# Mask bias and scaling of the running maximum on ScalarE, the old maximum as a column of one VectorE reduction, decays issued ahead of exponentials

### What is the reference?

```python
def _L0_xattn_ref(hidden_states_query, hidden_states_key, attention_mask, Wq, bq, Wk, bk, Wv, bv):
    q = _split_heads(hidden_states_query @ Wq.T + bq)
    k = _split_heads(hidden_states_key @ Wk.T + bk)
    v = _split_heads(hidden_states_key @ Wv.T + bv)
    scores = jnp.einsum('bhqd,bhkd->bhqk', q * scale, k)
    scores = scores + ((1.0 - attention_mask) * -10000.0)[:, None, :, :]
    probs = jax.nn.softmax(scores, axis=-1)
    ctx = jnp.einsum('bhqk,bhkd->bhqd', probs, v)
```

### What was edited?

The old maximum lives in `tile_max`, as column 3 or 0 beside the two halves' columns 1 and 2, so one reduction over neighbouring columns gives the new running maximum. ScalarE scales and shifts it into the bf16 tile that TensorE turns (`max_out`). ScalarE also makes the mask's bias, in tiles 4 and 5 between its copies and its first exponential. In the second attention the decays are issued ahead of the two exponentials of their tile (in the first they keep their place behind the copies; in its last tiles, where VectorE adds all the bias, they too go ahead). GpSimd's ternary pieces move from all tiles of blocks 1 to 9 to tiles 1 to 6 of blocks 1 to 10 and some around them. Some VectorE additions that prepare the second attention move from block 3 to block 11, and the row copy of the last, short block comes one tile after its chain.

```diff
-        tile_max = sb("tile_max", [P, H, 2])
-        block_max = sb("block_max", [P, H])
+        tile_max = sb("tile_max", [P, H, 4])
...
-        TERN_AT = tuple(range(GT))
+        TERN_AT = [(0, t) for t in range(3, 7)] + [(m, t) for m in range(1, 11) for t in range(1, 7)] + [(11, 2)] * 4 + [(11, 3)] * 4
...
         def run_max(m):
-            return max_of_head[m % 2][:, :]
+            return tile_max[:, :, (3, 0)[m % 2]:(3, 0)[m % 2] + 1]
...
         def rowed(m, t):
-            return stage(m, SPLIT) if is_split(m) and t == SPLIT - 1 else stage(m + 1) if t == ROWS_AT and m % NG + 1 < NG else None
-
+            if is_split(m) and t == SPLIT - 1:
+                return stage(m, SPLIT)
+            if m % NG + 1 == NG:
+                return None
+            return stage(m + 1) if t == (ROWS_AT if size(m + 1) == GT else LONE_FROM + 1) else None
...
-        BIAS_AT = 3
+        BIAS_AT = NG - 2
...
+            def max_out(s):
+                act.wait_ge(sig("max_chain"), s + 1)
+                need("max_turned", s - 1)
+                if s < NG:
+                    nc.scalar.activation(max_of_head[s % 2][:, :], run_max(s).rearrange("p h o -> p (h o)"), ACT.Identity,
+                                         scale=1 / MASK_SCALE, bias=mask_shift).then_inc(sig("max_set"), 1)
+                else:
+                    nc.scalar.copy(max_of_head[s % 2][:, :], run_max(s).rearrange("p h o -> p (h o)")).then_inc(sig("max_set"), 1)
+
+            def mask_bias(m, part):
+                b = m % 2
+                act.wait_ge(sig(f"mask_t_loaded{b}"), m // 2 * 16 + 16)
+                t = mask_t[b][:, half_cols(m, part)]
+                nc.scalar.activation(t, t, ACT.Identity, scale=1 / MASK_SCALE, bias=mask_shift).then_inc(sig("bias_t"), 1)
...
                         if l == 0 and lone(m, t):
+                            decays_out(m, t)
                             exp_in_place(m, t, 1)
                             exp_in_place(m, t, 0)
                             lent_out(m, t)
+                            chained_out(m, t)
                             projected(m, t)
                         elif l == 0:
                             copy_second(T)
                             if T == 0:
                                 abs_sum(2)
+                            decays_out(m, t)
                             lent_out(m, t)
+                            if m + 2 < NG and t in (4, 5):
+                                mask_bias(m + 1, t - 4)
                             exp_in_place(m, t, 0)
+                            chained_out(m, t)
                             projected(m, t)
                             exp_in_place(m, t, 1)
                         else:
+                            decays_out(m, t)
                             exp_scores(m, t, int(lone(m, t)))
                             exp_scores(m, t, 1 - int(lone(m, t)))
                             lent_out(m, t)
+                            chained_out(m, t)
                             projected(m, t)
...
-            def chain(m):
-                c = sig("max_chain")
-                of, first = block_of(m)
+            def chain(s):
+                of, first = block_of(s)
                 one = first or halves(of) == 1
                 dve.wait_ge(sig("max_free"), maxima0(of) + (H if one else 2 * H))
-                ins = v.tensor_reduce(block_max[:, :], tile_max[:, :, 0:1] if one else tile_max[:, :, :], AX_X, ALU.max)
-                if m < NG:
-                    link(ins)
-                    ins = v.scalar_tensor_tensor(out=block_max[:, :], in0=block_max[:, :], scalar=1 / MASK_SCALE,
-                                                 in1=mask_shift.to_broadcast([P, H]), op0=ALU.mult, op1=ALU.add)
-                ins.then_inc(c, 1)
-                dve.wait_ge(c, 2 * m + 1)
-                need("max_turned", m - 1)
-                v.tensor_tensor(run_max(m), block_max[:, :], run_max(m - 1), ALU.max).then_inc(c, 1)
-                dve.wait_ge(c, 2 * m + 2)
+                need("max_set", s - 1)
+                cols = (slice(0, 2) if one else slice(0, 3), slice(1, 4, 2) if one else slice(1, 4))[s % 2]
+                v.tensor_reduce(run_max(s), tile_max[:, :, cols], AX_X, ALU.max).then_inc(sig("max_chain"), 1)
+                dve.wait_ge(sig("max_chain"), s + 1)
...
-            def mask_bias(m, part):
-                b = m % 2
-                dve.wait_ge(sig(f"mask_t_loaded{b}"), m // 2 * 16 + 16)
-                t = mask_t[b][:, half_cols(m, part)]
-                v.scalar_tensor_tensor(out=t, in0=t, scalar=10000.0, in1=mask_shift.to_broadcast([P, HALF]),
-                                       op0=ALU.mult, op1=ALU.add).then_inc(sig("bias_t"), 1)
...
             def turn_max(m, bank):
-                pe.wait_ge(sig("max_chain"), 2 * m + 2)
+                pe.wait_ge(sig("max_set"), m + 1)
```

More of the change, by code:

```diff
@@ L146, in perceiver @@
         PIECES = 2 * FF // PIECE
-        TERN_AT = tuple(range(GT))
+        TERN_AT = [(0, t) for t in range(3, 7)] + [(m, t) for m in range(1, 11) for t in range(1, 7)] + [(11, 2)] * 4 + [(11, 3)] * 4
+        assert len(TERN_AT) == 9 * PIECES
         def prob(T, half):
@@ L604, in _ @@
                         high(m + 1, 1)
-                    if 0 < m <= 9 and t in TERN_AT:
-                        ternary(GT * (m - 1) + TERN_AT.index(t))
                     if t == 3 and m + 2 < BLOCKS and m + 2 not in (NG, NG + 1):
@@ L612, in _ @@
                         max_change(rowed(m, t))
+                    for i in range(len(TERN_AT)):
+                        if TERN_AT[i] == (m, t):
+                            ternary(i)
                     if TAPS_AT <= m < TAPS_AT + FC // 2 and t in (1, 3, 5):
@@ L740, in lent_out, with decays_out, chained_out @@
             def lent_out(m, t):
+                if rowed(m, t):
+                    rows_out(rowed(m, t), turn_bank(m, t))
+            def decays_out(m, t):
                 if decayed_in(m, t):
                     decay_out(stage(m, t))
-                if rowed(m, t):
-                    rows_out(rowed(m, t), turn_bank(m, t))
+            def chained_out(m, t):
+                if chained(m, t):
+                    max_out(chained(m, t))
             def projected(m, t):
@@ L783, in _ @@
                             abs_sum(u - 7)
+                max_out(NG * l)
                 rows_out(NG * l)
@@ L982, in maximum @@
                 if j == 0:
-                    need("max_chain", 2 * stage(m))
+                    need("max_chain", stage(m))
                 dve.wait_ge(sig("max_ready"), J + 1)
@@ L989, in maximum @@
                     ins = v.tensor_tensor_reduce(unread[:, j % 2, 0:width(m)], max_bank(m, j)[:, 0:width(m)], mask_n[m % 2][:, half_cols(m, half)],
-                                                 1.0, -3e38, ALU.add, ALU.max, tile_max[:, h, half:half + 1])
+                                                 1.0, -3e38, ALU.add, ALU.max, tile_max[:, h, 1 + half:2 + half])
                 else:
-                    ins = v.tensor_reduce(tile_max[:, h, half:half + 1], max_bank(m, j)[:, 0:width(m)], AX_X, ALU.max)
+                    ins = v.tensor_reduce(tile_max[:, h, 1 + half:2 + half], max_bank(m, j)[:, 0:width(m)], AX_X, ALU.max)
                 ins.then_inc(sig("max_free"), 1)
@@ L998, in pair_maximum @@
                 if i == 0:
-                    need("max_chain", 2 * stage(m))
+                    need("max_chain", stage(m))
                 dve.wait_ge(sig("max_ready"), maxima0(m) + 2 * i + 2)
-                v.tensor_reduce(tile_max[:, :, half].rearrange("p (c g z) -> p c g z", c=DC, z=2)[:, c, g:g + 2, zz],
+                v.tensor_reduce(tile_max[:, :, 1 + half].rearrange("p (c g z) -> p c g z", c=DC, z=2)[:, c, g:g + 2, zz],
                                 pair_bank(i)[:, :, 0:HALF], AX_X, ALU.max).then_inc(sig("max_free"), 2)
-            def chain(m):
-                c = sig("max_chain")
-                of, first = block_of(m)
+            def chain(s):
+                of, first = block_of(s)
                 one = first or halves(of) == 1
                 dve.wait_ge(sig("max_free"), maxima0(of) + (H if one else 2 * H))
-                ins = v.tensor_reduce(block_max[:, :], tile_max[:, :, 0:1] if one else tile_max[:, :, :], AX_X, ALU.max)
-                if m < NG:
-                    link(ins)
-                    ins = v.scalar_tensor_tensor(out=block_max[:, :], in0=block_max[:, :], scalar=1 / MASK_SCALE,
-                                                 in1=mask_shift.to_broadcast([P, H]), op0=ALU.mult, op1=ALU.add)
-                ins.then_inc(c, 1)
-                dve.wait_ge(c, 2 * m + 1)
-                need("max_turned", m - 1)
-                v.tensor_tensor(run_max(m), block_max[:, :], run_max(m - 1), ALU.max).then_inc(c, 1)
-                dve.wait_ge(c, 2 * m + 2)
+                need("max_set", s - 1)
```

(7 more changed lines are left out.)

### Where does the old version spend its time?

How to read it: one execution, slowest core, us unless ns; L and a number is a source line. 1 busy time by engine, 2 the same in 40 slices (tenths; PEclk the granted TensorE clock), 3 DMA queues, 4 the chain that set the end, 5 groups by cost and what they waited for, 6 DMA issues and landing times.

```text
span 1008.0 us, 37248 instructions
## 1 busy us (share of the span) xinstructions
PE 938.2 (93%) x16290; PEld 575.7 (57%) x16291; DVE 737.4 (73%) x1594; ACT 684.1 (68%) x953; POOL 407.5 (40%) x365
## 2 busy tenths in 40 slices
PE   8899999999999999997887789999999999999877
PEld 3355555555555655555563455656656666566666
DVE  5798999999999899885447766556555666556566
ACT  2678878888887888876563456566666666665753
POOL 4258988899889988750100010011101001110010
PEclk9999999999999999999999899999999999999999
DMA  8402201211220210123005001011001101000000
GB/s 336 146 21 84 86 24 64 86 36 53 86 84 5 86 55 8 65 96 125 1 12 198 1 2 45 2 44 45 20 26 45 44 3 44 13 3 3 3 1 6
DMA packets 14994, 53.08 MB, mean 53 GB/s; under 512 B 4336, under 2 KB 5744, under 8 KB 10992
## 3 DMA queue, kind: packets, MB, share of 16 engines
q1 hardware_dynamic: 14832, 50.70, 14.4%
HBM read 50.56 MB, written 0.13 MB: 50 GB/s over the span
## 4 chain that ended last, share of the span: by engine, by line
PE 64%; DVE 16%; issue 12%; ACT 6%; DMA 1%; SPq 0%; DVEq 0%; ACTq 0%; POOLq 0%
PE ps_proj L1374 14%; PE ps_out L1471 13%; PE ps_scores L1450 11%; PE ps_proj L1389 8%; PE ps_max L1396 7%; DVE unread L989 4%; PE ps_scores L1446 3%; DVE tile_max L992 2%; ACT probs L738 2%; ACT decay L707 2%; DVE probs L1057 1%; DVE probs L1075 1%; DVE masks L1066 1%; DVE tile_max L989 1%; DVE ps_out L1040 1%
## 5 line engine op out<-in xcount | busy, mean ns | idle before, releaser
L992 DVE TENSOR_REDUCE tile_max<-ps_max 128x1 f32<-128x512 f32 (+1 forms) x293 | 188.3, 674 | 124.6 <-PE ps_max L1396 122.0
L580 POOL TENSOR_TENSOR probs<-probs,masks 128x512 f32<-128x512 f32 x180 | 227.5, 1286 | 69.4 <-ACT probs L724 68.8
L732 ACT ACTIVATE probs<-probs 128x1024 f32<-128x1024 f32 x196 | 207.0, 1056 | 71.6 <-DVE probs L1057 56.4
L738 ACT ACTIVATE probs<-ps_scores 128x1024 f32<-128x1024 f32 x192 | 186.3, 1021 | 86.2 <-PE ps_scores L1450 86.1
L1450 PE MATMUL ps_scores<-q_pad,k_full 32*128 32x256 f32 x3072 | 236.0, 376 | 0.0
L1471 PE MATMUL ps_out<-probs,values 128*32 128x128 f32 x6272 | 216.6, 277 | 4.8 <-DVE ps_out L1040 2.8
L989 DVE CUSTOM_DVE_ANT_0 unread<-ps_max,masks 128x512 bf16<-128x512 f32 (+1 forms) x293 | 189.8, 674 | 34.9 <-PE ps_max L1396 33.4
L1450 PEld LDWEIGHTS ps_scores<-q_pad,k_full 32*128 32x128 f32 x3072 | 189.1, 186 | 8.5
L1471 PEld LDWEIGHTS ps_out<-probs,values 128*32 128x32 f32 x6272 | 159.2, 110 | 57.6 <-issue 51.4
L1396 PE MATMUL ps_max<-k_high,q_high 32*128 32x512 bf16 (+1 forms) x590 | 155.9, 382 | 32.4 <-DVE tile_max L992 15.4
L1374 PE MATMUL ps_proj<-wv,ctx_t 128*32 128x256 f32 x2752 | 164.9, 380 | 0.0
(11 more groups left out here) (302 smaller groups left out, 858.7 us busy)
## 6 DMA issues: line engine op xcount, KB each, us to landing
ctx_t<-in_ctx_t SPq DMA_DIRECT2D x23, 1024.0 KB, 5.9
masks<-in_mask_n SPq DMA_DIRECT2D x12, 512.0 KB, 3.6
masks<-in_mask_t SPq DMA_DIRECT2D x12, 512.0 KB, 4.0
room_w<-in_L_attn_f_w SPq DMA_DIRECT2D x2, 1024.0 KB, 9.0
room_w<-in_L_ffn_w SPq DMA_DIRECT2D x2, 1024.0 KB, 7.4
ctx_t<-in_ctx_t SPq DMA_DIRECT2D x2, 512.0 KB, 6.5
room_w<-in_L_ffn_w_gate SPq DMA_DIRECT2D x1, 1024.0 KB, 11.4
room_w<-in_L_ffn_w_up SPq DMA_DIRECT2D x1, 1024.0 KB, 13.8
```

Source lines behind the costliest of these rows:

```text
L580: nc.gpsimd.tensor_tensor(p, p, three(mask_t[m % 2], GT)[:, t, :].unsqueeze(1).to_broadcast([P, 4, P]), ALU.add).then_inc(sig("bias_added" ...
L732: nc.scalar.activation(prob(T, half), prob(T, half), ACT.Exp).then_inc(sig(f"exp_done{half}"), 1)
L738: nc.scalar.activation(prob(T, half), scores_in(m, t, half).rearrange("p a n -> p (a n)"), ACT.Exp).then_inc(sig(f"exp_done{half}"), 1)
L992: ins = v.tensor_reduce(tile_max[:, h, half:half + 1], max_bank(m, j)[:, 0:width(m)], AX_X, ALU.max)
```

### How fast was the old version?

| what | value |
|---|---|
| median of 3 runs | 1012.31 us (1011.79 to 1016.0) |
| profiled execution: own time, span | 1009.68 us, 1008.0 us |
| busy share of the span: TensorE, VectorE, ScalarE, GpSimd | 93%, 73%, 68%, 40% |
| busy from 200 to 240 us (first attention): TensorE, VectorE, ScalarE, GpSimd | 38.82, 36.38, 33.18, 36.02 us |
| busy from 560 us to the end (second attention and tail): the same | 420.74, 276.79, 269.50, 46.75 us |
| granted clock of TensorE in the stretches up to 560 us, and after | 1.00, 0.99 |
| L1066, mask bias, VectorE, 128x512 f32 (80 to 440 us) | 20 of mean 1171 ns, 23.4 us |
| L1009, L1012, L1017, the chain, VectorE (80 to 440 us) | 10 each, mean 186, 494, 337 ns |
| L691, L699, ScalarE, 512 wide, with a bias and as a copy | mean 670 and 577 ns |
| L707, decays, ScalarE (80 to 440 us) | 30, mean 430 and 418 ns |

### What was predicted before the run?

TensorE was taken to bound both attentions, losing time waiting for VectorE and at block starts. 1012.3 us less 17 for VectorE's relief, less 7 for the decays, plus 3 for ScalarE gave 991 us, range 981 to 1002.

### What happened to the run time?

The edit saved 3.1% of the run time.

The changed kernel takes 981.57 us (median of 4 runs, 979.86 to 982.43) beside 1012.05 us for the kernel before (1010.85 to 1016.0): ratio 0.969, 95% interval 0.966 to 0.9721. That is some 30 us less where about 21 us were forecast; the time lies at the lower edge of the range. The profiled execution of the changed kernel, 979.86 us, is the shortest of its four.

The account below looks back on a forecast made before the run.

Parts of the forecast that it names:

- VectorE's relief: First attention: taking mask bias and two of three maximum-chain operations from VectorE saves 1.5 to 1.7 us a block, 17 us.
- ScalarE's new work: First attention: the small scaling stands before the second exponential, whose loop is as long as the tile; 3 us charged.
- 14 stages, 7 us: Second attention's block starts: decays ahead of the exponentials are done before TensorE wants them, saving 7 us over 14 stages.
- The price of 0.6 us: Second attention, a block's start: two tiles take 9.30 us, one tile is 4.23 and the turn 0.22, so 0.6 lost.
- the strongest way to slower: Bias and scaling lengthen ScalarE's loop 1.5 us a block, decays waiting for GpSimd delay exponentials: 1018 us; slower 0.03.
- The mask's bias fits into ScalarE's idle 0.74 us: First attention: ScalarE idles 0.74 us per ordinary tile for VectorE's biased scores; a bias operation of 0.58 to 0.67 us fits.
- The scaling: First attention: ScalarE's small scaling before the second exponential takes some 0.2 us and has no idle place.
- One reduction is left and fits into VectorE's spare time: First attention's maximum chain: VectorE keeps only one reduction of 0.19 us, which fits into its spare time.

### Why was the prediction right in its direction and too small?

The forecast was 991 us: 17 us from VectorE's relief in the first attention, 7 us from the decays in the second, less 3 us for ScalarE's new work. It came to 981.57 us. **The main cause is that TensorE no longer waits at two places: for VectorE in the tiles with the mask's bias and the maximum chain of every block of the first attention (most of 13.35 us), and for the decayed sums and the maxima's rows at the starts of the blocks, mostly the irregular ones (16.6 us in the four later stages, a part of it clock).** Put back alone, the mask's bias on VectorE cost 9.4 us, the three-operation chain 5.1 us, the decays behind the exponentials 14.8 us, and the late turn for the short last block 4.5 us. These add up to 33.9 us, 3 us more than the whole of about 30.5; the differences between whole runs are uncertain by some us.

- *The decays, "14 stages, 7 us".* This is the step that failed: the term was mis-sized. With the decays alone put back behind the exponentials the kernel took 996.37 us, 14.8 us more. The price of 0.6 us came from one start of a full block (and 14 times 0.6 are 8.4, not 7). In the full blocks it was exact: 0.62 us each, 5.00 us over eight blocks, and all of it came back as a loss when the decays were put behind (277.93 us against 277.97 before). But the split blocks, which run in two halves, and the short ones, of two tiles, have few or no projections for TensorE to do while it waits. In the last block of the first attention one start cost 2.83 us of waiting, before the change and with the decays put back, and 0.43 with the decays ahead; in the split blocks TensorE's gap was 14.21 us before, 10.71 after, and 14.00 with the decays alone put back. The first attention's end was not counted at all.
- *The earlier turn of the short block's maxima* was in the diff, and the forecast put it at nothing without a reason. Put back alone it cost 4.5 us. It is also what makes the decays' new place good at the end of the second attention: the strongest way to slower named in the forecast, decays that wait for GpSimd's difference and hold up the exponentials (its 1018 us was given without a sum), is what happened there once the turn was late again (ScalarE idle 1.72 us for GpSimd, last stage 109.14 us, 0.88 us worse than before the change).
- *VectorE's relief, 17 us, less 3 us for ScalarE: net 14 us.* The relief is right in its mechanism. The ten block periods went from 361.08 to 347.73 us, 13.35 us, of which some 0.7 us (an estimate from one period of 36.65 us among others of 35.96) belong to other VectorE additions that the change moved away. The net is right in size partly by luck, as the 3 us were charged to an engine for which no run shows a cost. The four tiles with the mask's bias and the chain took 18.81 us before, 1.77 us more than four ordinary ones; 1.38 us of it came back and 0.39 us a block stayed. One half of that is a second exponential that starts late behind GpSimd's additions, and it starts just as late with the mask's bias back on VectorE (3.79 us behind the tile's weighing against 3.80, ordinary 3.46). The other half lies in the tile with the reduction, where TensorE stands behind a maximum on VectorE that starts some 0.2 us late; why it does stays open.
- *The mask's bias fits into ScalarE's idle 0.74 us.* Right, by a hair. The operation took 0.73 us, not the 0.58 to 0.67 estimated from others, and left 0.19 us of idle time in one of its two tiles, where consecutive operations overlap, and none in the other. The scaling took 0.31 us and not 0.2.
- *One reduction is left and fits into VectorE's spare time.* Right but for at most the 0.2 us just named: VectorE does not appear in the chain of waits in these tiles any more, while with three operations put back it does (0.20, 0.60 and 0.42 us), and the stage takes 354.2 us.
- *The clock* made a part of it. At the start of the second attention TensorE has gaps of up to 3 us, and its granted clock fell for some us behind them in every profile: the stage of the split blocks ran at 0.96 before, 0.98 after, and 0.92 with the decays behind. For the same instructions TensorE was busy 64.52, 63.10 and 67.58 us. So of the 4.92 us gained there 3.50 are gap and 1.42 busy time, and of the loss with the decays put back a part is clock as well.
- *GpSimd's new order of ternary pieces* was rightly left out: with the old order alone put back, the ten periods took 347.75 us against 347.73.

### What carries over to other kernels?

A wait that costs little in a regular block can cost several times as much in the first, last or split ones, where the waiting engine has nothing else queued: price it in each kind of stage before multiplying. And give every line of the diff a term in the sum, if only with a reason for zero. Work moved to a nearly full engine is paid least where that engine waits for the very one that is relieved. Moving a step ahead in an in-order queue is only good if its input is there by then; here that took an earlier turn of the maxima, and without it the end of the second attention was slower than before.

### What did the runs show of the hardware?

- VectorE and GpSimd held each other up on operands in SBUF, in either direction: the mask's bias took 1.41 to 1.82 us in the eleven places where GpSimd's addition was under way and 0.68 to 0.74 us in the eleven where it was just ending; then GpSimd's 1.14 us operation took 1.59 us. VectorE's form with one SBUF input waited as well (up to 1.54 us). ScalarE's operation for the same work took 732 to 745 ns, all 22 times, beside the same GpSimd additions.
- TensorE's granted clock fell for some us in the split blocks of every profile (from 568 to 572 us before: 0.50, the lower of its levels, 1.2 GHz) behind gaps of 1 to 3 us, although TensorE was busy for 80% and more of the stage; in the 8 us ahead of that fall it had been busy for 3.3. How deep it fell differed between kernels that do the same there: the stage took 73.81 us at 0.98 and 76.83 us at 0.91. And the same wait of 2.83 us at the end of the first attention left the clock at 1.00 in the kernel before and was followed by 4 us at 0.60 in the one with the decays put behind.
